# A conv and scan kernel on one core: all stores of the main loop move from SyncE's queue to ScalarE's, and SyncE's loads change places

## The chip, the cores and the metric

One core of one Trainium2 chip runs the whole kernel. The metric is the device time in microseconds (us) of one launch; a kernel is run several times and the median is taken. The core has five engines that run side by side and meet only at semaphores: TensorE (PE; its weight loads are PEld), VectorE (DVE), ScalarE (ACT), GpSimd (POOL) and SyncE (SP). The 16 DMA engines move data between HBM and SBUF. An engine starts a transfer by an instruction in its own order (SPq and ACTq in the rows); an instruction that waits holds up all that stand behind it on that engine.

## The reference

The input x is [8, 96, 96, 256] in float32: eight images of 96 by 96 positions (L = 9216) with 256 channels.

```
h      = layernorm(x) * ln_g + ln_b
xg     = h @ w_in + b_in                    # 256 -> 512
x_in, gate = split(xg);  gate = sigmoid(gate)
u      = silu(depthwise_conv3x3(x_in) + conv_b)
y_row  = bid(u in row order);  y_col = bid(u in column order)
y      = 0.5 * (y_row + y_col) * gate
out    = x + y @ w_out + b_out

bid(s) = 0.5 * (scan(s) + reversed scan of reversed s)
scan(s): r[t] = cumsum(s*b / a^t);  r * a^t * c + s * d    # per channel
```

The scan runs along the whole image, 9216 positions, so the gated output of an image needs the finished scans of that image.

## The kernel before, in words

**Units and periods.** 256 channels are two halves of 128 partitions (k = 0, 1), so eight images make 16 units. The main loop has 16 periods n = 0 to 15 of 12 steps s each. In period n VectorE scans unit n (an image half held in `slot[par]`, par = n % 2), along columns (in `u_col`) and along rows, forwards and backwards, and leaves the sums in the same slot. At the same time ScalarE and TensorE make the conv of unit n+1 into the other slot, `slot[1 - par]`; TensorE projects tiles of 384 positions ("x jobs") for the conv input of later images; and from period 2 on it makes the gate of tiles of an earlier image and the output ("g jobs"). A unit's sums don't stay in SBUF: they go to HBM (`scan_scratch`, `s_d`), in six pieces of 1536 columns (768 KB), and come back tile by tile as `sg`. The conv input goes through HBM as well (`xin_scratch`), from the tile `xs`.

**One step, by engine.** TensorE: transpose `xn_g` into `ps_g` (L589), transpose `xa` into `ps_x` (L589), conv plane 0 (L616), project the gate (L595), conv plane 1, project the conv input (L595), output projection (L626, L628). ScalarE, in this order: evict `xt_g` (L780), evict `xt_x` (L787), SiLU of the step before's plane 1, in steps 8 to 11 copies of rows (L754), tanh of the gate (L805), SiLU of plane 0 (L742), normalise `xa` (L719), store the output tile (L761), normalise `xn_g` (L719), evict `xs` (L823), in steps 7 to 11 more copies of rows. VectorE: two scans, residual add (L1125), adds, two scans, gated product `sg` (L1131), statistics (L1041, L1046), adds.

**SyncE's order in a step** (L499 to L549): the conv input's planes for a later step (`load_conv_input`); in step 0 the first piece of the sums (`store_sums(0)`); `sg` (L520); `xa` (L386); the store of `xs` of the step before (L355); table chunk 0 (`load_tab(0)`, L506); the gate's tile `xg` (L391); in steps 0 to 4 the sums' piece s+1 (L482); table chunk 1.

**What ties them at the boundary of two periods.** After its last add of a period VectorE clears `state` (L1199), which counts up `s_ready`: all sums of the unit stand in their slot. The first piece's store waits for it. Two things wait for a piece to have landed (`s_stored[r]`): the SiLU that overwrites the slot (L740 for even steps below 6, the first in step 0; L790 for the rest), in every period with stores, and, in even periods only (`par == 0`), the load of `sg` in steps 0, 4 and 8 (L517), since there the sums read back are those stored just now. Stores of sums happen in periods 1 to 14. The two waits:

```
518   wait_alone(sp, s_stored[s // 4], n * 16)       # par == 0 and s in (0, 4, 8), ahead of the sg load
741   wait_alone(act, s_stored[s // 2], n * 16)      # s even and < 6, plane 0: ahead of the SiLU
```

The order of each engine is written out by hand, the same in all periods but for the cases at both ends.

Of the kernel before, what the change touches and what calls it, by code (L numbers as in the profile page):

```python
# [79 lines left out]
def conv_seq_kernel(nc, x, ln_g, ln_b, w_in, b_in, conv_w, conv_b, a_logit, ssm_b, ssm_c, ssm_d,  # L80
# [6 lines left out]
    PER_UNIT = QUARTERS * STEPS  # L87
# [8 lines left out]
    PIECES = HALF  # L96
    PIECE = L // PIECES
    RING = 6 * PER_UNIT
    UNITS = KH * IMAGES
# [25 lines left out]
    with ctx:  # L125
# [111 lines left out]
        s_ready = sem("s_ready")  # L237
# [22 lines left out]
        def wait_alone(eng, s, value):  # L260


            eng.wait_ge(s, value)
            if not isinstance(value, int):
                eng.sem_inc(passed, 1)
# [4 lines left out]
        def has_x(n, s, more=0):  # L270

            return x_job(n, s) + more < ALL_JOBS
# [55 lines left out]
        def s_image(n, par):  # L328

            return (n - par) // 2 - 1 + par  # L330
# [15 lines left out]
        def store_conv_input(eng, n, par, s):  # L346

            wait_alone(eng, x_out, finished(x_job(n, s)))
            if x_job(n, s) >= JOBS:
                eng.dma_start(z_d[x_job(n, s) - JOBS], xs[:, :, :, :, :].rearrange("p k a r w -> p (k a r w)")  # L350
                              ).then_inc(xin_stored, 16)
                return
            job = LEAD - IMAGE_JOBS + par * PER_UNIT + s
            image = (n - par) // 2 + (1 + job // IMAGE_JOBS)
            eng.dma_start(xin_rows(image, job % IMAGE_JOBS),  # L355
                          xs[:, :, :, :, :].rearrange("p k a r w -> p (k a) (r w)")).then_inc(xin_stored, 16)
# [21 lines left out]
        def _(sp):  # L378
# [10 lines left out]
            def load_xg(g, r):  # L389

                sp.dma_start(xg[r][:, :, :], x_t[bass.ds(g, 1)].rearrange("o p i d -> (o p) i d")  # L391
                             ).then_inc(xg_loaded[r], 16)
# [81 lines left out]

            def period(n, par, x=False, conv=False, scan=False, gate=False):
                static = isinstance(n, int)
                def store_sums(r):

                    if r == 0:
                        wait_alone(sp, s_ready, n)  # L480
                    lo, hi = PIECE * r, PIECE * (r + 1)
                    sp.dma_start(s_d[s_image(n, par), 1 - par, :, lo:hi], slotf[1 - par][:, lo:hi]  # L482
                                 ).then_inc(s_stored[r], 16)

                def load_conv_input(s, e):

                    following = s == PER_UNIT - 1
                    c = 0 if following else s + 1
                    fresh = (par == 0) if following else (par == 1)
                    image = (n - par) // 2 + (1 if following else par)  # L490
                    last = min(2 * c + 2, IMAGE_JOBS - 1)
                    if fresh and not (static and image * IMAGE_JOBS + last < LEAD):
                        wait_alone(sp, xin_stored, xin_count(image * IMAGE_JOBS + last))
                    wait_alone(sp, conv_done, plane_done(2 * ((n + 1) * PER_UNIT + s) - 1))
                    load_rows(image, par if following else 1 - par, c, 1 - e)

                storing = (scan or gate) and (not static or 1 <= n <= UNITS - 2)

                def step(s, e):  # L499
                    def load_tab(k):  # L500
                        i = s * 2 + (2 + k)
                        whose = par if i < 2 * PER_UNIT else 1 - par
                        if static and n == UNITS - 1 and i >= 2 * PER_UNIT:
                            return
                        wait_alone(sp, scan_b, n * (2 * PER_UNIT) + (i + 1))
                        sp.dma_start(tab[:, k, :], tab_d[whose, :, i % PER_UNIT * CH:(i % PER_UNIT + 1) * CH]  # L506
                                     ).then_inc(tab_loaded[k], 16)

                    if scan and static and n == 0 and s == 0:
                        load_tab(0)  # L510
                    if conv and s < PER_UNIT - 1 or s == PER_UNIT - 1 and (not static or n <= UNITS - 3):
                        load_conv_input(s, e)
                    if storing and s == 0:
                        store_sums(0)
                    if gate:
                        g = g_job(n, s)
                        if par == 0 and s in (0, 4, 8):  # L517
                            wait_alone(sp, s_stored[s // 4], n * 16)
                        wait_alone(sp, o_proj, before(g))
                        sp.dma_start(sg[:, :, :],  # L520
                                     s_d[g_image(n, par)][:, :, bass.ds((s + par * PER_UNIT) * JOB, JOB)]
                                     .rearrange("k p t -> p k t")).then_inc(sg_loaded, 16)
                    if x and has_x(n, s, 2):
                        g = x_job(n, s)
                        wait_alone(sp, x_turned, finished(g))
                        load_x(g + 2, e)
                    if x and has_x(n, s, -1) and not (static and n == 0 and s == 0):
                        if s == 0:
                            store_conv_input(sp, n - 1, 1 - par, PER_UNIT - 1)
                        else:  # L530
                            store_conv_input(sp, n, par, s - 1)

                    if scan and not (static and n == 0 and s == 0):
                        load_tab(0)
                    if gate:
                        g = g_job(n, s) + 1
                        if not static or n > 2 or s > 1:
                            wait_alone(sp, o_stored[(s + 1) % 3], ((n - 2) * (PER_UNIT // 3) + (s + 1) // 3) * 16)
                        load_xg(g, (s + 1) % 3)
                    if n == UNITS - 1 and s < 6:  # L540
                        load_gate(s)
                    if storing and s < PIECES - 1:
                        store_sums(s + 1)
                    if scan:
                        load_tab(1)
                    if n == UNITS - 1 and s == 10:
                        sp.wait_ge(u_col_read, UNITS * PER_UNIT)
                        for r in range(3):
                            load_tiles(r)  # L549
                if gate and static and n == 2:  # L550
                    load_xg(0, 0)
                run_steps(step)
                if gate and par == 0:
                    for r in range(PIECES // 2, PIECES):
                        wait_alone(sp, s_stored[r], n * 16)
# [146 lines left out]
        def _(act):  # L702
# [61 lines left out]
            def period(n, par, x=False, conv=False, scan=False, gate=False):  # L764
# [5 lines left out]
                if gate and static and n == 2:  # L770
                    norm_g(2, 0)

                def step(s, e):
                    fixed = isinstance(s, int)
                    gx, gg = x_job(n, s), g_job(n, s)
# [25 lines left out]
                    if gate:  # L801

                        act.wait_ge(g_proj, finished(gg))
                        for j in range(KH):
                            ins = act.activation(ps_g[:, j, 0:JOB], ps_g[:, j, 0:JOB], ACT.Tanh,  # L805
                                                 bias=hbg_c[:, j:j + 1], scale=0.5)
                        ins.then_inc(g_act, 1)
                    if conv and s < PER_UNIT - 1:
                        silu(n, 1 - par, s, 0)
                    if x and has_x(n, s, 1):  # L810
# [5 lines left out]
                    if x and has_x(n, s):  # L816
                        act.wait_ge(x_proj, finished(gx))
                        act.wait_ge(xin_stored, xin_count(gx - 1))
                        for j in range(KH) if gx >= JOBS else ():
                            ins = act.activation(xs[:, j, :, :, :].rearrange("p a r w -> p (a r w)"), ps_x[:, j, 0:JOB],  # L820
                                                 ACT.Tanh, bias=hbg_c[:, j:j + 1], scale=0.5)
                        for j in range(KH) if gx < JOBS else ():
                            ins = act.activation(xs[:, j, :, :, :],  # L823
                                                 ps_x[:, j, 0:JOB].rearrange("p (r a w) -> p a r w", a=2, w=WW),
                                                 ACT.Identity, bias=bx_c[:, j:j + 1])
                        ins.then_inc(x_out, 1)
                    if conv:
                        for c in LATE.get(s, ()):
                            copy_rows(n, 1 - par, c, scan)
# [469 lines left out]
```

## Time and profile before

| | before |
|---|---|
| median of 3 runs | 3006.23 us (3004.13 to 3006.29) |
| profiled execution, its own time | 2996.27 us |
| its span | 2994.5 us |
| PE busy | 2764.9 us, 92% |
| DVE busy | 2777.0 us, 93% |
| ACT busy | 1867.2 us, 62% |
| mean granted TensorE clock | 0.981 of full speed |
| DMA packets' time, SyncE's queue (q1) | 80.8% of 16 engines' span |
| the same, ScalarE's queue (q10) | 6.5% |

The profile is of one execution, and the time of the runs is about 10 us above it. In the table the busy times are of the whole span; the first 560 us (set-up and two periods without a gate) and the last 230 are less full than the middle.

### The profile page before, as it was taken

The page shows a single profiled execution, that of the slowest core. Times are in us where ns is not written, and L with a number is a line of the kernel's source. Part 1 is how long each engine was busy: PE and PEld are TensorE (multiplying, and loading weights), DVE is VectorE, ACT ScalarE, POOL GpSimd, SP SyncE. Part 2 cuts the span into 40 slices and gives each one's busy share as a digit, 9 for nine tenths or more (in the row PEclk, how much of TensorE's full clock was granted, in tenths as well). Part 3 has the DMA queues.
Part 4 walks back from the last instruction along what each step waited for, and adds up shares of the span by engine and source line. Part 5 has one row for each costly group of instructions (what it writes and reads, how often), then busy time and mean ns, then how long its engine had stood idle before and what let it go on. Part 6 is the DMA issues. An engine that isn't in the chain of part 4 may idle for free.

```text
span 2994.5 us, 48703 instructions
## 1 busy us (share of the span) xinstructions
PE 2764.9 (92%) x17480; PEld 1623.8 (54%) x17480; DVE 2777.0 (93%) x3280; ACT 1867.2 (62%) x3226; POOL 1211.9 (40%) x1157
## 2 busy tenths in 40 slices
PE   4887767999999999999999999999999999999869
PEld 3443323555556555555555555555655555555548
DVE  7549999999999999999999999999999999889995
ACT  5653536576666757667675766667575766758620
POOL 4325656353433535364453546355353433111100
PEclk9998897999999999999999999999999999999999
DMA  5977787989899898989989898998989899897767
GB/s 150 312 206 190 217 226 210 290 248 306 247 280 272 258 299 244 300 246 289 272 250 305 241 313 243 280 283 265 294 239 304 246 294 274 274 286 231 253 207 272
DMA packets 427952, 779.68 MB, mean 260 GB/s; under 512 B 42816, under 2 KB 282944, under 8 KB 427712
## 3 DMA queue, kind: packets, MB, share of 16 engines
q1 hardware_dynamic: 398832, 700.27, 80.8%
q10 hardware_dynamic: 28880, 76.30, 6.5%
q8 instruction: 140, 2.29, 0.3%
q14 instruction: 100, 0.82, 0.1%
HBM read 539.71 MB, written 236.72 MB: 259 GB/s over the span
## 4 chain that ended last, share of the span: by engine, by line
issue 43%; POOL 32%; PE 15%; DVE 7%; DMA 2%; ACT 1%; SPq 0%; POOLq 0%; ACTq 0%; DVEq 0%
POOL ln_x L911 10%; POOL lt L906 6%; POOL ln_x L913 6%; POOL lt L907 5%; PE ps_o L628 4%; PE ps_c L616 4%; POOL ln_gt L926 3%; PE ps_g L595 3%; PE ps_x L595 2%; POOL ln_ring L916 2%; PE ps_g L628 1%; DVE hs L1101 1%; DVE hs L1064 1%; DMA xg<-in_x_dram 1%; DVE hs L1083 1%
## 5 line engine op out<-in xcount | busy, mean ns | idle before, releaser
L616 PE MATMUL ps_c<-cb,wc 128*32 128x380 f32 (+1 forms) x9216 | 833.5, 498 | 23.3 <-ACT slot L742 16.6
L906 POOL TENSOR_SCALAR lt<-mv 128x3 f32<-128x3 f32 x192 | 212.3, 1106 | 1288.1 <-DVE mv L1046 1288.1
L595 PE MATMUL ps_x<-xt_x,w_in_sb 128*128 128x384 f32 x1616 | 575.6, 499 | 0.0
L628 PE MATMUL ps_o<-w_out_sb,sg 128*128 128x256 f32 x2016 | 538.7, 399 | 0.0
L616 PEld LDWEIGHTS ps_c<-cb,wc 128*32 128x32 f32 x9216 | 267.0, 111 | 474.5 <-issue 435.7
L595 PE MATMUL ps_g<-xt_g,w_in_sb 128*128 128x384 f32 x1344 | 478.4, 499 | 9.9 <-ACT xt_g L780 9.9
L628 PEld LDWEIGHTS ps_o<-w_out_sb,sg 128*128 128x128 f32 x2016 | 434.6, 256 | 72.0 <-issue 31.6
L595 PEld LDWEIGHTS ps_x<-xt_x,w_in_sb 128*128 128x128 f32 x1616 | 294.4, 191 | 272.7 <-issue 108.1
L719 ACT ACTIVATE xa<-xa,ln_x 128x256 f32<-128x256 f32 x606 | 320.0, 600 | 145.9 <-POOL ln_ring L916 145.8
L805 ACT ACTIVATE ps_g<-ps_g,more 128x384 f32<-128x384 f32 x336 | 172.9, 553 | 364.8 <-PE ps_g L595 364.8
L595 PEld LDWEIGHTS ps_g<-xt_g,w_in_sb 128*128 128x128 f32 x1344 | 241.5, 189 | 243.0 <-issue 95.2
L719 ACT ACTIVATE xn_g<-xg,ln_gt 128x256 f32<-128x256 f32 x504 | 266.5, 594 | 164.3 <-issue 161.6
L780 ACT ACTIVATE xt_g<-ps_g,cols 128x384 f32<-128x384 f32 x336 | 207.3, 668 | 243.8 <-PE ps_g L589 243.2
L911 POOL TENSOR_TENSOR ln_x<-lt,mhalf 128x3 f32<-128x3 f32 x192 | 350.0, 1823 | 16.4 <-ACT xa L719 0.4
L754 ACT ACTIVATE u_col<-slot 128x768 f32<-128x768 f32 x192 | 293.6, 1584 | 0.0
L1101 DVE TENSOR_TENSOR hs<-hs,u_col 128x768 f32<-128x768 f32 x192 | 280.7, 1509 | 0.0
L926 POOL COPY ln_gt<-ln_ring 128x6 f32<-128x6 f32 x168 | 128.9, 767 | 324.1 <-ACT xn_g L719 324.1
L742 ACT ACTIVATE slot<-ps_c,cols 128x384 f32<-128x384 f32 x384 | 222.1, 589 | 22.5 <-PE ps_c L616 14.9
L1131 DVE SCALAR_TENSOR_TENSOR sg<-ps_g,sg 128x768 f32<-128x768 f32 x168 | 159.8, 951 | 65.2 <-ACT ps_g L805 59.7
L787 ACT ACTIVATE xt_x<-ps_x,cols 128x384 f32<-128x384 f32 x328 | 202.3, 673 | 0.2
L1041 DVE BATCH_NORM_STATS2 bst<-xa 128x6 f32<-128x256 f32 x534 | 190.7, 415 | 6.4 <-DMA xa<-in_x_dram 6.4
L913 POOL TENSOR_TENSOR ln_x<-lt,ln_x 128x3 f32<-128x3 f32 x192 | 189.4, 986 | 15.0
(111 smaller groups left out, 3948.1 us busy)
## 6 DMA issues: line engine op xcount, KB each, us to landing
cb<-xin_scratch SPq DMA_DIRECT2D x768, 192.0 KB, 5.4
tab<-ratio_scratch SPq DMA_DIRECT2D x384, 384.0 KB, 5.6
xa<-in_x_dram SPq DMA_DIRECT2D x204, 384.0 KB, 5.0
xg<-in_x_dram SPq DMA_DIRECT2D x183, 384.0 KB, 6.4
xin_scratch<-xs SPq DMA_DIRECT2D x178, 384.0 KB, 5.8
out_dram<-xg ACTq DMA_DIRECT2D x169, 384.0 KB, 5.5
scan_scratch<-slot SPq DMA_DIRECT2D x84, 768.0 KB, 8.3
sg<-scan_scratch SPq DMA_DIRECT2D x168, 384.0 KB, 4.2
```

The costliest lines, as they stand in the source:

```text
L595: ins = pe.matmul(ps_t[:, j, 0:JOB], w_in_sb[:, k, first + j * P:first + (j + 1) * P], src[:, k, :], start=(k == 0), stop=(k == KH - 1))
L616: ins = pe.matmul(acc[b][WIDE * g:WIDE * (g + 1), :, lo:hi], wc[:, j, g, dw + 1, b, :], cb[e][:, g, :, lo + dw:hi + dw], start=(dw == 0), ...
L628: ins = pe.matmul(o, parts[k].rearrange("c (p i) -> c i p", i=TILES)[:, t, :], w_out_sb[:, k, :], start=False, stop=(k == KH - 1))
L719: ins = act.activation(dst[:, t, :], src[:, t, :], ACT.Identity, bias=numbers[:, TILES + t:TILES + t + 1], scale=numbers[:, t:t + 1])
L742: ins = act.activation(slotc[j][:, bass.ds(s, 1), :, b, :].rearrange("p o m w -> p (o m) w"), acc[b][:, :, :], ACT.Silu, bias=cb_c[:, j:j ...
L754: act.activation(u_col[:, :, c * CR:(c + 1) * CR].rearrange("p w r -> p r w"), slot[j][:, c * CR:(c + 1) * CR, :], ACT.Copy).then_inc(ucol ...
L780: ins = act.activation(xt_g[:, k, :], ps_g[:, k, 0:JOB], ACT.Identity, bias=b_c[:, k:k + 1], scale=g_c[:, k:k + 1])
L906: pool.tensor_scalar(lt[:, 0, :], mv[:, :, 1], 1.0, LN_EPS, ALU.mult, ALU.add).then_inc(ln_step, 1)
L911: pool.tensor_tensor(ln_x[e][:, 0:TILES], lt[:, 0, :], mhalf[:, :], ALU.pow).then_inc(ln_step, 1)
L913: pool.tensor_tensor(ln_x[e][:, TILES:2 * TILES], lt[:, 1, :], ln_x[e][:, 0:TILES], ALU.mult).then_inc(ln_step, 1)
L926: pool.tensor_copy(ln_gt[:, :], ln_ring[:, g % RING, :]).then_inc(ln_copied, 1)
L1101: dve.tensor_tensor(rows, rows, turned, ALU.add).then_inc(u_col_read, 1)
```

## The change

SyncE's `store_sums` and its use of `store_conv_input` are gone. ScalarE now issues, in step 0, the sums' pieces 0 and 1 behind tanh and ahead of the SiLU of plane 0; in steps 1 to 4 piece s+1 at the end of the step; and in every step with an x job the store of `xs` directly behind its eviction, in the same step. On SyncE the gate's tile `xg` is loaded ahead of table chunk 0. The waits for landed pieces (L518, L741) stay where they are. The prologue and the tail are not touched.

```diff
@@ SyncE
-                def store_sums(r):
-                    if r == 0:
-                        wait_alone(sp, s_ready, n)
-                    lo, hi = PIECE * r, PIECE * (r + 1)
-                    sp.dma_start(s_d[s_image(n, par), 1 - par, :, lo:hi], slotf[1 - par][:, lo:hi]
-                                 ).then_inc(s_stored[r], 16)
...
-                    if storing and s == 0:
-                        store_sums(0)
                     if gate:
                         g = g_job(n, s)
...
                         load_x(g + 2, e)
-                    if x and has_x(n, s, -1) and not (static and n == 0 and s == 0):
-                        if s == 0:
-                            store_conv_input(sp, n - 1, 1 - par, PER_UNIT - 1)
-                        else:
-                            store_conv_input(sp, n, par, s - 1)
-
-                    if scan and not (static and n == 0 and s == 0):
-                        load_tab(0)
                     if gate:
                         g = g_job(n, s) + 1
...
                         load_xg(g, (s + 1) % 3)
+                    if scan and not (static and n == 0 and s == 0):
+                        load_tab(0)
...
-                    if storing and s < PIECES - 1:
-                        store_sums(s + 1)
@@ ScalarE
+                def store_sums(r):
+                    act.wait_ge(s_ready, n)
+                    lo, hi = PIECE * r, PIECE * (r + 1)
+                    act.dma_start(s_d[s_image(n, par), 1 - par, :, lo:hi], slotf[1 - par][:, lo:hi]
+                                  ).then_inc(s_stored[r], 16)
+
+                storing = 1 <= n <= UNITS - 2
...
                             ins = act.activation(ps_g[:, j, 0:JOB], ps_g[:, j, 0:JOB], ACT.Tanh,
                                                  bias=hbg_c[:, j:j + 1], scale=0.5)
                         ins.then_inc(g_act, 1)
+                    if storing and s == 0:
+                        store_sums(0)
+                        store_sums(1)
                     if conv and s < PER_UNIT - 1:
                         silu(n, 1 - par, s, 0)
...
                                                  ACT.Identity, bias=bx_c[:, j:j + 1])
                         ins.then_inc(x_out, 1)
+                        store_conv_input(act, n, par, s)
+                    if storing and 0 < s < PIECES - 1:
+                        store_sums(s + 1)
                     if conv:
                         for c in LATE.get(s, ()):
                             copy_rows(n, 1 - par, c, scan)
```

## Rows read from the trace of the kernel before

**Rows 1.** Windows, step 3 of period 9: length, busy PE PEld DVE ACT POOL, PEclk, DMA, GB/s

```profile
1755.31:1769.56 14.25, 14.25 (x95) 8.52 (x94) 14.08 (x20) 8.50 (x17) 4.49 (x9) 1.00 1.04 309
```

**Rows 2.** Waits, 560 to 2500 us: who for whom, us in total, times, longest

```profile
DVE sg L1131 <- ACT ps_g L805: 36.5, 56, 2.1
PE ps_o L626 <- DVE sg L1131: 20.8, 23, 1.4
PE ps_g L589 <- ACT xn_g L719: 14.0, 12, 2.8
DVE sg L1131 <- DMA sg<-scan_scratch: 4.0, 4, 2.0
```

**Rows 3.** Timeline, boundary into period 8: start, length, engine, line, operation, [idle before]

```profile
1552.07 0.06 DVE L1199 MEMSET state<- 128x2 f32 x1
1552.15 0.34 SPq L482 DMA_DIRECT2D scan_scratch<-slot  x1
1556.96 1.03 ACT L805 ACTIVATE ps_g<-ps_g,more 128x384 f32<-128x384 f32 x2 [3.13 <-PE ps_g L595]
1557.37 0.38 SPq L520 DMA_DIRECT2D sg<-scan_scratch  x1
1557.91 0.58 ACT L742 ACTIVATE slot<-ps_c,cols 128x384 f32<-128x384 f32 x1
...
1561.80 0.96 DVE L1131 SCALAR_TENSOR_TENSOR sg<-ps_g,sg 128x768 f32<-128x768 f32 x1 [1.97 <-DMA sg<-scan_scratch]
...
1562.82 0.28 PE L626 MATMUL ps_o<-bo,ones 128*128 128x256 bf16 x1 [1.06 <-DVE sg L1131]
...
1566.10 1.59 ACT L719 ACTIVATE xn_g<-xg,ln_gt 128x256 f32<-128x256 f32 x3 [6.14 <-issue]
...
1567.73 0.87 PE L589 MATMUL ps_g<-ident,xn_g 128*128 128x128 f32 x6 [1.64 <-ACT xn_g L719]
```

**Rows 4.** Timeline, boundary into period 9

```profile
1726.81 0.06 DVE L1199 MEMSET state<- 128x2 f32 x1
...
1731.70 0.56 ACT L805 ACTIVATE ps_g<-ps_g,more 128x384 f32<-128x384 f32 x1 [3.13 <-PE ps_g L595]
1731.88 0.34 ACTq L761 DMA_DIRECT2D out_dram<-xg  x1
...
1734.49 0.94 DVE L1131 SCALAR_TENSOR_TENSOR sg<-ps_g,sg 128x768 f32<-128x768 f32 x1
...
1739.86 0.88 PE L589 MATMUL ps_g<-ident,xn_g 128*128 128x128 f32 x6 [0.25 <-ACT xn_g L719]
```

**Rows 5.** Timeline, boundary into period 10: first sums store, and the sg load behind it

```profile
1899.10 0.34 SPq L482 DMA_DIRECT2D scan_scratch<-slot  x1
1902.35 0.38 SPq L520 DMA_DIRECT2D sg<-scan_scratch  x1
```

**Rows 6.** Timeline and window behind the boundary into period 4

```profile
870.81 1.48 PE L589 MATMUL ps_g<-ident,xn_g 128*128 128x128 f32 x6 [2.80 <-ACT xn_g L719]
...
871.21:873.21 2.00, 2.00 (x12) 1.96 (x10) 2.00 (x3) 1.36 (x4) 0.48 (x1) 0.50 1.07 188
```

**Rows 7.** Timeline, tanh and gated product of step 0 in periods 2 and 14

```profile
516.13 1.03 ACT L805 ACTIVATE ps_g<-ps_g,more 128x384 f32<-128x384 f32 x2 [4.87 <-PE ps_g L595]
517.19 0.96 DVE L1131 SCALAR_TENSOR_TENSOR sg<-ps_g,sg 128x768 f32<-128x768 f32 x1 [5.44 <-ACT ps_g L805]
...
2595.72 0.56 ACT L805 ACTIVATE ps_g<-ps_g,more 128x384 f32<-128x384 f32 x1 [3.13 <-PE ps_g L595]
...
2597.93 0.94 DVE L1131 SCALAR_TENSOR_TENSOR sg<-ps_g,sg 128x768 f32<-128x768 f32 x1
```

**Rows 8.** Timeline, step 9 to 10 of period 7, behind two copies of rows

```profile
1523.53 1.21 ACT L780 ACTIVATE xt_g<-ps_g,cols 128x384 f32<-128x384 f32 x2
...
1524.25 0.53 SPq L355 DMA_DIRECT2D xin_scratch<-xs  x1
...
1525.81 2.85 PE L595 MATMUL ps_g<-xt_g,w_in_sb 128*128 128x384 f32 x8
```

More of the change, by code:

```diff
@@ L495, in load_conv_input @@
                     load_rows(image, par if following else 1 - par, c, 1 - e)
-                storing = (scan or gate) and (not static or 1 <= n <= UNITS - 2)
                 def step(s, e):
```

## The prediction

> **What bounds the kernel now.** I read the windows view first, then the waits, then the timelines of the boundaries between periods. The sixteen periods are the kernel: twelve steps each. One step in the full part is 14.25 us of matmuls on TensorE, laid end to end [rows 1]. From 560 to 2500 us the whole list of TensorE's waits comes to about 39 us in 1940, and two rows hold most of it: 20.8 us for VectorE's gated product `sg` and 14.0 us for ScalarE's normalised tile `xn_g` [rows 2]. VectorE waits almost as little: 36.5 us for ScalarE's tanh and 4.0 us, in 4 events, for the load of `sg` [rows 2]. So both engines are full, neither has more than about 2% to give, and a stall of either of some us is a loss unless the other's slack takes it up. The DMA engines are full too in the first half of a period: in the third step of period 9 their share is 1.04, beside a TensorE that is busy 14.25 us of 14.25 [rows 1]. SyncE's queue is no bound: each step it waits for others.
>
> Where do the waits sit? At the boundary between two periods. I call M the moment at which VectorE clears `state`, which releases the stores of the sums. Going into period 8, M is 1552.07. SyncE issues the first piece at 1552.15; its next issue, the load of `sg`, comes at 1557.37, when that piece has landed (an even period waits for it before it reads the sums back). The `sg` product follows at 1561.80 after 1.97 us of waiting [rows 3]. Going into period 9 there is no such wait: the product runs at 1734.49, which is M+7.7, and did not wait [rows 4].
>
> **The change, part by part.**
>
> *1. First pieces of the sums: from SyncE at M+0.1 to ScalarE behind tanh.* This carries the forecast. The new place is behind both tanh instructions of step 0. Tanh starts at M+4.9, at 1556.96 with M 1552.07, and at 1731.70 with M 1726.81 [rows 3, 4]; it waits for TensorE's gate projection, so the store can't leave earlier. ScalarE's sequencer runs ahead of its engine (an output store was issued 0.18 us after the tanh began, with a second tanh still to run [rows 4]), so I take 0.1 us to the issue. The store then needs 4.3 us to land: the two rows I show are 5.2 (1552.15 to 1557.37) [rows 3] and 3.2 (1899.10 to 1902.35) [rows 5]. Then 0.1 to SyncE's issue of `sg`, whose wait has stayed where it was, and 4.4 for the load (1557.37 to 1561.80 [rows 3]) plus 0.4 that I add because the second piece, 768 KB, now leaves directly behind the first and is in flight beside it. Sum: `sg` is ready at tanh + 9.3, which is M+14.2. Bounds: 3.2 and 4.0 give tanh + 7.4; 5.2 and 6.0 give tanh + 11.4.
>
> What of it is on the path: VectorE's product could have started at M+7.7 [rows 4]. It now waits 6.5 us in each even period, where it waited 4.0/5 = 0.8 on average over the five into periods 4, 6, 8, 10, 12 [rows 2]. VectorE's slack is 36.5 us over some 11 periods, 3.3 each; part of it lies behind the steps in which TensorE already waits for VectorE (23 times [rows 2]), so I let it hide 1.3 (bounds 0 and 3.3). Net 6.5 - 0.8 - 1.3 = 4.4 us, five times: 22 us.
>
> TensorE's own count agrees in size. Its output projection began at 1562.82 after 1.06 us of waiting, so it was ready for it at M+9.7 [rows 3]; it would now start at M+14.2+0.96+0.1 = M+15.3, an idle time of 5.6 us. The matmuls are 3.1 us, so its next transposes start at M+18.4 against M+15.7 in period 8 [rows 3]: plus 2.7. The granted clock adds to that: after an idle time of 2.80 us the six transposes took 1.48 us [rows 6], where the same six took 0.87 in period 8 [rows 3], and the window behind shows a granted clock of 0.50, the lower level of 1.2 GHz [rows 6]. Six matmuls cost 0.6; I estimate 2 us for an idle time twice as long. So 2.7 without and 4.7 with the clock: TensorE alone asks for no more than VectorE does, and the two run beside each other, so they aren't added.
>
> Period 2 and period 14 have their tanh elsewhere. Period 2: tanh at 516.13, so `sg` at 525.4, against a product that ran at 517.19 [rows 7]: 8.2 - 1.3 = 6.9 us. Period 14: tanh 2595.72, so 2605.0 against 2597.93 [rows 7]: 7.1 - 1.3 = 5.8 us. Seven even boundaries: 22 + 6.9 + 5.8 = 34.7 us.
>
> *2. ScalarE's own wait for the same store.* The SiLU of step 0 writes into the piece being stored, and waits for its landing in every storing period, odd ones too. Before, it ran at 1557.91, just behind tanh, the store having landed [rows 3]. Now it stands, and everything behind it on ScalarE stands: the norm of `xa`, the output store, the norm of `xg`, the eviction of `xs`. In an odd period: store issued 1731.8, landed 1736.1, SiLU 0.5, three norms of `xa` 1.5, three of `xg` 1.59: done at 1739.7. TensorE's transposes of that tile began at 1739.86 after 0.25 of waiting [rows 4]. Nothing, then; at a landing of 5.2 it is plus 0.7, at 3.2 minus 0.3. In even periods it is hidden: `xn_g` was written from 1566.10 on [rows 3], and TensorE now comes at M+18.4 = 1570.5 at the earliest. I take 0 for the six odd ones (bounds -2 and +5 in all), and 0 for period 1, where nothing is gated yet.
>
> *3. The other pieces and the conv input's store on ScalarE.* Each step gains one store behind the eviction, for whose end the sequencer waits; 0.53 us to issue [rows 8]. Steps 1 to 4 gain a sums store too. In light steps ScalarE then waits 2 to 3 us for TensorE, which hides about 1.1. The tight place is where two copies of rows follow: `xt_g` ends 1523.53+1.21 = 1524.74 and TensorE takes it at 1525.81 [rows 8], so 1.07 of cover against about 0.7 of delay. 0 us; if an issue took over 1 us there it would be 0.3 per step, in three steps of 14 periods, 12 us at worst. What stood behind the store on SyncE gains its 0.5 us, at a queue that waits for others anyway: 0. The conv input lands some 3 us earlier, and no wait names it as late: 0.
>
> *4. Gate tile ahead of the table chunk.* In an odd boundary the `xg` load no longer stands behind M; it would have given back the 0.25 us above, were it not for part 2. The table chunk goes out behind one more issue of under 1 us. In even boundaries both now stand behind `sg`: the chunk leaves at about M+11 and VectorE, itself late, wants it at about M+17.6. I take 0 (bounds 0 and +1 seven times).
>
> The DMA engines are the same 16, and full after a boundary [rows 1]. The Trainium skill, "DMA: Bandwidth & Descriptors", section "Issuing engines are not separate DMA queues", says that issuing from several engines at once saves only the sequencer's time, usually small beside the transfer. By that rule parts 3 and 4 gain nothing but 0.5 us of issue per step, and the sum stays as it is.
>
> Sum against the profiled execution: 2996.27 + 34.7 = 3031. The median of the runs is 3006.23, 10 us above the profiled one, so the prediction for the median is 3041.
>
> **The rivals.**
>
> *A. Faster: loads freed from stores.* The stores leave SyncE's queue, so loads in the full stretch don't stand behind 768 KB pieces and land sooner, the first sums load included. It can give at most what TensorE waits for at the boundaries: 14.0 us [rows 2], so 2992 against the profiled time, 3002 with part of part 1 eaten; I name 2995. For: share 1.04 [rows 1]. Against: what delays `sg` is a semaphore, not a queue. It decides only if `sg` is ready before about M+8, and the store is not even issued before M+5. The same page, section "Queues, rings and completion order", has each DMA engine take turns between the queue rows with work; that is the rule behind this rival.
>
> *B. Same: slack takes it.* If `sg` is ready at tanh + 6 (M+10.9) and VectorE's whole 3.3 us of slack lies ahead of TensorE's need, then 3.2 - 0.8 - 3.3 is below nothing: 3006. It needs landings below any of rows 3 and 5.
>
> *C. Much slower.* The store and `sg` land late because the burst collects (tanh + 11.4 and more), the slack hides nothing, the clock's 2 us come on top, odd periods lose 0.7 and the tight steps 12 us: 7 x (6.4 + 2) + 4 + 12 = 75 us, 3081.
>
> **How the numbers follow.** Forecast 0.63, C 0.13, A 0.13, B 0.11. The likeliest has its own range from its bounds: 7 x (tanh + 7.4, all else equal) is 35 - 13 = 22, less 2: 3026; with tanh + 11.4, 35 + 14 + 5 = 54: 3060. To hold 8 in 10 the range takes B in and the near side of C: 3004 to 3065; left out are A and the far part of C. A measurement tells about 0.2%, 6 us, from no change. Faster by more: A, 0.13. Within: B less a little, 0.09. Slower: 0.78.
>
> **What would show it.** In the profile after: the first sums store on ScalarE's queue 0.1 us behind tanh; the `sg` issue at M+9.4 in even periods; a row "VectorE `sg` waited for the DMA of `sg`" of some 45 us over seven events instead of 4.0; even periods 4 to 5 us longer than now (174.7 in period 8 from 1552.07 to 1726.81 [rows 3, 4]), odd ones unchanged at the 0.5 us level; a half clock behind the boundaries. The forecast is wrong if `sg` is ready before M+11, if even and odd periods change alike, or if steps 1 to 11 change at all.

## The result, and the profile after

The changed kernel takes 3028.16 us (median, 3027.27 to 3031.18), beside 3005.18 for the kernel before: a ratio of 1.0091, 95% interval 1.0078 to 1.0104. It is 27 us slower by the ratio. The forecast was 3041, with a range from 3004 to 3065. The profiled execution is 32 us above the one of before (spans 3026.7 and 2994.5). The profiled execution of before lies 9 us below its median, that of after at its own; the counts below are between the two profiled executions, so they come to more than the medians do.

The length of a period is the distance between two clearings of `state`. In both traces I took all of them; in us:

| periods | before | after | difference | forecast |
|---|---|---|---|---|
| 2 | 177.7 | 184.5 | +6.8 | +6.9 |
| 4, 6, 8, 10, 12 together | 874.5 | 892.3 | +17.8 | +22 |
| 14 | 170.0 | 176.2 | +6.2 | +5.8 |
| 3, 5, 7, 9, 11 together | 863.0 | 865.0 | +2.0 | 0 for 3 to 13 |
| 13 | 169.4 | 168.5 | -0.9 | |
| 1 and 15 | 303.1 | 304.1 | +1.0 | |

The seven even ones hold 30.8 us of the 32, the odd ones of 3 to 13 together 1.1. The medians differ by less (23 us, 27 by the ratio), and which periods the other executions of the kernel before spend their 9 us in isn't known: only profiled executions show periods. The timeline of the kernel after, at the boundary into period 8, is the counterpart of [rows 3] (start, length, engine, line, operation; L794 is the tanh, L722 the SiLU, L1126 the gated product, L606 the output projection, L569 the transposes):

```profile
1562.03 0.06 DVE L1194 MEMSET state<- 128x2 f32 x1
...
1566.93 0.56 ACT L794 ACTIVATE ps_g<-ps_g,more 128x384 f32<-128x384 f32 x1 [2.51 <-PE ps_g L575]
1566.94 0.82 ACTq L757 DMA_DIRECT2D scan_scratch<-slot  x2
...
1570.26 0.38 SPq L508 DMA_DIRECT2D sg<-scan_scratch  x1
1570.33 0.58 ACT L722 ACTIVATE slot<-ps_c,cols 128x384 f32<-128x384 f32 x1 [2.37 <-DMA scan_scratch<-slot]
...
1575.73 0.96 DVE L1126 SCALAR_TENSOR_TENSOR sg<-ps_g,sg 128x768 f32<-128x768 f32 x1 [5.71 <-DMA sg<-scan_scratch]
1576.75 0.39 PE L606 MATMUL ps_o<-bo,ones 128*128 128x256 bf16 x1 [5.02 <-DVE sg L1126]
...
1582.48 0.86 PE L569 MATMUL ps_g<-ident,xn_g 128*128 128x128 f32 x6
```

With M = 1562.03: tanh at M+4.90, both stores issued at M+4.91, before the tanh has done its work. The load of `sg` follows at M+8.23, within 0.1 us of the SiLU; both had waited for the same landing, 3.3 us after the issue. The product starts at M+13.7, 5.47 us after its load was issued, having waited 5.71; TensorE stood for 5.02 us. Before, the same product ran at M+9.7 in this period and at M+7.7 where it had no wait [rows 3, 4]. The other even boundaries from 4 to 12 look alike: the landing takes 3.3 us in each, and the product starts 5.1 to 5.6 us after its load was issued.

The windows on the same stretch of the kernel after (length, busy PE, PEld, DVE, ACT, POOL, granted clock, DMA share, GB/s) show what the idle time leads to: the granted clock is at 0.50, the level of 1.2 GHz, while the output projection runs.

```profile
1575.50:1577.50 2.00, 0.75 (x3) 0.66 (x4) 1.52 (x3) 0.00 (x0) 0.00 (x0) 0.56 1.04 418
1577.50:1579.50 2.00, 2.00 (x7) 1.46 (x6) 1.90 (x7) 1.59 (x4) 0.89 (x2) 0.50 1.06 346
1579.50:1581.50 2.00, 2.00 (x6) 1.46 (x6) 2.00 (x2) 0.93 (x2) 1.92 (x2) 0.50 1.08 218
```

From the projection's first matmul to the transposes behind it are 5.73 us here and were 4.91 less 1.64 of idle time, 3.27, in [rows 3]: the low clock takes 2.5 us of TensorE in this period. It is the dearest one. Over the five from 4 to 12 the same stretch takes 4.4 to 5.7 us, 5.1 in the mean, against 3.1 where nothing is waited for, so some 2 us. The page of the profile gives the mean clock as 0.973, against 0.981.

The waits between 560 and 2500 us, to set beside [rows 2] (who for whom, us in total, times, longest):

```profile
PE ps_o L606 <- DVE sg L1126: 44.5, 27, 5.1
DVE sg L1126 <- ACT ps_g L794: 29.8, 45, 2.3
DVE sg L1126 <- DMA sg<-scan_scratch: 28.3, 5, 5.8
PE ps_g L569 <- ACT xn_g L699: 3.1, 3, 2.0
```

The wait for the load of `sg` went from 4.0 to 28.3 us in five events, and TensorE's wait for that product from 20.8 to 44.5. But one row went the other way: TensorE's waits for `xn_g` fell from 14.0 to 3.1. The loss is a sum of a larger loss and a gain that I had not forecast. In the five even periods from 4 to 12 the transposes of `xn_g` in step 1 start 4.7 us later than before in the mean (M+19.8, before M+15.0), and the rest of the period, from there to the next clearing, is 1.2 us shorter.

At the boundary into period 9, an odd one, the counterpart of [rows 4] in the kernel after:

```profile
1741.35 0.06 DVE L1194 MEMSET state<- 128x2 f32 x1
1741.80 0.44 SPq L391 DMA_DIRECT2D xg<-in_x_dram  x1
...
1746.25 0.82 ACTq L757 DMA_DIRECT2D scan_scratch<-slot  x2
...
1752.54 0.58 ACT L722 ACTIVATE slot<-ps_c,cols 128x384 f32<-128x384 f32 x1 [5.27 <-DMA scan_scratch<-slot]
...
1754.50 1.57 ACT L699 ACTIVATE xn_g<-xg,ln_gt 128x256 f32<-128x256 f32 x3
1756.12 1.10 PE L569 MATMUL ps_g<-ident,xn_g 128*128 128x128 f32 x6 [1.97 <-ACT xn_g L699]
```

Here no load waits for the store, but ScalarE does: its SiLU stands 5.27 us until a landing 6.2 us after the issue, the norm of `xg` comes behind it though `xg` was loaded long ago, and TensorE loses 1.97 us. This is the worst of the odd boundaries (period 9 is 3.0 us longer than before); in most the landing is quicker.

### The profile page after: what moved, and what is told of

Its sections match the earlier page's. It is cut to its first block, busy times and chain, and to the rows that moved or that the text cites. A ratio compares the mean times of both kernels' runs of the same rounds, so it can differ in the third digit from the quotient of the medians.

```text
span 3026.7 us, 48703 instructions
## 1 busy us (share of the span) xinstructions
PE 2776.1 (92%) x17480; PEld 1631.2 (54%) x17480; DVE 2775.8 (92%) x3280; ACT 1869.0 (62%) x3226; POOL 1160.0 (38%) x1157
## 4 chain that ended last, share of the span: by engine, by line
PE 60%; DVE 22%; DMA 8%; issue 6%; ACT 4%; SPq 0%; ACTq 0%; DVEq 0%
PE ps_c L596 16%; PE ps_o L608 14%; PE ps_g L575 11%; PE ps_x L575 10%; DVE hs L1096 5%; PE ps_g L569 3%; DMA sg<-scan_scratch 3%; DVE hs L1078 3%; DVE hs L1059 3%; PE ps_x L569 3%; DMA xg<-in_x_dram 2%; PE ps_o L606 2%; DMA scan_scratch<-slot 2%; DVE slot L1078 2%; DVE slot L1059 2%
## 5 line engine op out<-in xcount | busy, mean ns | idle before, releaser
L608 PE MATMUL ps_o<-w_out_sb,sg 128*128 128x256 f32 x2016 | 551.7, 406 | 0.0
L794 ACT ACTIVATE ps_g<-ps_g,more 128x384 f32<-128x384 f32 x336 | 172.9, 553 | 350.0 <-PE ps_g L575 350.0
L722 ACT ACTIVATE slot<-ps_c,cols 128x384 f32<-128x384 f32 x384 | 221.7, 587 | 65.2 <-DMA scan_scratch<-slot 48.0
L1126 DVE SCALAR_TENSOR_TENSOR sg<-ps_g,sg 128x768 f32<-128x768 f32 x168 | 159.1, 947 | 96.8 <-DMA sg<-scan_scratch 48.5
L921 POOL COPY ln_gt<-ln_ring 128x6 f32<-128x6 f32 x168 | 109.6, 653 | 324.8 <-ACT xn_g L699 324.8
L606 PE MATMUL ps_o<-bo,ones 128*128 128x256 bf16 x540 | 151.3, 280 | 86.3 <-DVE sg L1126 84.3
```

The lines of the kernel that those rows point to most:

```text
L606: pe.matmul(o, ones3[:, :], bo3[:, :], start=True, stop=False)
L608: ins = pe.matmul(o, parts[k].rearrange("c (p i) -> c i p", i=TILES)[:, t, :], w_out_sb[:, k, :], start=False, stop=(k == KH - 1))
L722: ins = act.activation(slotc[j][:, bass.ds(s, 1), :, b, :].rearrange("p o m w -> p (o m) w"), acc[b][:, :, :], ACT.Silu, bias=cb_c[:, j:j ...
```

## The experiments

All are medians of several runs; "before" is the kernel before run on the same chip in the same session, and each ratio is with that. The changed kernel's 3028.16 is from a session of its own, and the kernel before had medians from 3001.91 to 3005.18 in the four sessions, so a distance from 3028.16 is uncertain by some 3 us. Lengths of periods are of the one profiled execution of each kernel.

**The sums ahead of tanh.** The theory is the moment: the first piece leaves at M+4.9 instead of M+0.1.

```diff
                         ins.then_inc(x_evac, 1)
+                    if storing and s == 0:
+                        store_sums(0)
+                        store_sums(1)
...
                         ins.then_inc(g_act, 1)
-                    if storing and s == 0:
-                        store_sums(0)
-                        store_sums(1)
```

> The changed kernel with one thing moved: on ScalarE the sums' pieces 0 and 1 are issued behind the eviction of xt_x, ahead of tanh, instead of behind it. Theory (the loss is the first piece leaving at M+4.9 instead of M+0.1): the sg load of even periods is issued at about M+5 instead of M+8.2, the even periods fall from 177 to 179 us back to 174 to 175, the one into period 2 from 184.5 to 178, and the time is within 6 us of the kernel before, 3000 to 3010. Rival (a store on ScalarE's queue costs by itself, through issue time in order or through the two queues sharing the DMA engines): it stays above 3018.

Measured: 2981.18 us, ratio 0.9930 (0.9916 to 0.9944). The loss is gone, and 21 us more. The timeline, boundary into period 8:

```profile
1541.20 0.06 DVE L1194 MEMSET state<- 128x2 f32 x1
1541.29 0.82 ACTq L757 DMA_DIRECT2D scan_scratch<-slot  x2
1546.01 0.38 SPq L508 DMA_DIRECT2D sg<-scan_scratch  x1
...
1546.95 0.47 SPq L391 DMA_DIRECT2D xg<-in_x_dram  x1
...
1549.89 0.96 DVE L1126 SCALAR_TENSOR_TENSOR sg<-ps_g,sg 128x768 f32<-128x768 f32 x1 [0.71 <-DMA sg<-scan_scratch]
...
1554.49 0.88 PE L569 MATMUL ps_g<-ident,xn_g 128*128 128x128 f32 x6 [0.30 <-ACT xn_g L699]
```

Same queue, same count of stores; only the place in ScalarE's order differs, and the store is back at M+0.1, the `sg` load at M+4.8. The even periods from 4 to 12 take 860.7 us in all (before 874.5, after 892.3). The expected span, 3000 to 3010, was missed by 19 us at its lower end: something else in the change helps, and shows once the loss is out. The next three take the change apart.

**Each part alone, on the kernel before.**

```diff
# conv input store only
-                    if x and has_x(n, s, -1) and not (static and n == 0 and s == 0):
...                  # on SyncE
+                        store_conv_input(act, n, par, s)
# sums only: store_sums on ScalarE, 0 and 1 behind tanh, s + 1 at the end of steps 1 to 4
# gate tile first only
-                    if scan and not (static and n == 0 and s == 0):
-                        load_tab(0)
...
                         load_xg(g, (s + 1) % 3)
+                    if scan and not (static and n == 0 and s == 0):
+                        load_tab(0)
```

> The kernel before with only the conv input's store moved to ScalarE, behind its eviction. Theory: about 0.7 us of ScalarE per step, hidden in its idle time before the next eviction; periods as before, total -3 to +3 us. Rival (ScalarE's order is tight in steps 7 to 11 and TensorE waits for xt_g there): +5 to +12 us, and a wait of TensorE for xt_g at L595 that grows from 0.7 us.

> The kernel before with only the sums' stores moved to ScalarE, piece 0 and 1 behind tanh; the conv input's store and the load order stay. Theory: the whole loss is here, +20 to +32 us, in the even periods. Rival (the loss needs the conv input's stores beside them): under +12.

> The kernel before with only SyncE's order changed, the gate tile xg ahead of table chunk 0. Theory: at a boundary xg lands some 0.6 us earlier, TensorE's 14 us of waits for xn_g shrink by 0.5 us per period at most, total 0 to -7 us. Rival (the table chunk then comes late and VectorE waits for it): +3 to +10, with waits of VectorE's scans for the table.

| alone | median, us | ratio (95%) |
|---|---|---|
| conv input's store on ScalarE | 2987.52 | 0.9948 (0.9935 to 0.9960) |
| sums on ScalarE behind tanh | 3037.80 | 1.0123 (1.0104 to 1.0142) |
| gate tile ahead of the table chunk | 2983.93 | 0.9939 (0.9927 to 0.9952) |

The sums alone cost 36 us against 3002.09 before, a little over the upper end of what I expected of them. The other two gain 15 and 18, where I had expected nothing, or 7 at most. The waits of TensorE for `xn_g` say how. With the conv input's store moved:

```profile
PE ps_g L583 <- ACT xn_g L713: 6.2, 6, 1.8
DVE sg L1126 <- ACT ps_g L799: 25.8, 41, 1.4
```

and with the gate tile first:

```profile
PE ps_g L589 <- ACT xn_g L719: 7.7, 5, 2.1
DVE sg L1131 <- ACT ps_g L805: 24.8, 37, 1.4
```

14.0 us before [rows 2]. Each edit takes one transfer of 384 KB out from ahead of the gate tile on SyncE's queue. In a boundary the tile's load is the last to land of what step 1 needs. The profile gives no releaser for that wait of ScalarE's ("issue" in [rows 3]), but the landings do: into period 8 the load was issued at 1560.06 and landed 6.0 us later, and the norm began at 1566.10. In all ten boundaries into periods 3 to 12, in the kernel before and in the run with the gate tile first, the norm begins within about 0.1 us of that landing. In the kernel before, TensorE waits for nothing where the norm begins by M+10.9, 0.79 us where it begins at M+11.97 and 2.80 where at M+13.97: behind M+11 each microsecond is one of TensorE's. With either small edit the five odd boundaries have no such wait any more (the norm begins at M+8.8 to M+10.9); the even ones keep 0.8 to 2.1 us. In the run with the gate tile first it is issued 1.5 us behind `sg`, with the conv input's store but not the table chunk ahead of it; in the kernel before it was 2.7 us behind `sg`. The rows of that run at the boundary into period 8:

```profile
1549.03 0.38 SPq L520 DMA_DIRECT2D sg<-scan_scratch  x1
...
1550.54 1.05 SPq L391 DMA_DIRECT2D xg<-in_x_dram  x1
...
1556.79 1.59 ACT L719 ACTIVATE xn_g<-xg,ln_gt 128x256 f32<-128x256 f32 x3 [4.47 <-issue]
...
1558.43 0.87 PE L589 MATMUL ps_g<-ident,xn_g 128*128 128x128 f32 x6 [1.20 <-ACT xn_g L719]
```

The waits that shrank (7.8 and 6.3 us of `xn_g` between 560 and 2500 us) are to be set beside the profiled executions, whose spans of 2985.8 and 2985.6 us are 8.7 and 8.9 under that of before: most of the gain. The 15 and 18 of the medians are larger, since the profiled execution of before was a quick one and that with the gate tile first a slow one, 3.5 us above its median; what the other executions of before lose more of is not shown. The late table chunk is there, but small: with the gate tile first VectorE waits 5.4 us for it in all, 1.3 before.

**Do the two gains add in the changed kernel?** Their sum and the loss would be 36 - 15 - 18 = 3, and the change cost 27. So I put each back into the changed kernel.

```diff
# old load order: load_tab(0) ahead of load_xg again
# conv store on SyncE: store_conv_input(sp, ...) of the step before, as in the kernel before
```

> The changed kernel with SyncE's old load order, table chunk 0 ahead of the gate tile. Alone, the new order brought the kernel before 18 us. Theory (both small edits win by landing the gate tile of step 0 earlier, and one is enough, since the sum over both can't pass TensorE's 14 us of waits for xn_g): 0 to +4 against 3028. Rival (they add): +10 or more.

> The changed kernel with the conv input's store back on SyncE, so that the sums on ScalarE and the new load order are left. The same theory: 0 to +4 against 3028, since the new load order is still there. Rival (they add): +10 or more.

With the old load order 3035.80 (ratio 1.0106, 1.0087 to 1.0126), 7.6 us above the changed kernel by the medians and 5 by the ratios; with the conv input's store on SyncE 3028.48 (1.0084, 1.0068 to 1.0100), the same as the changed kernel. So in the changed kernel the load order gives back 5 to 8 us, a little more than the 4 that "one is enough" allowed and less than the 10 of its rival, though the intervals of the two ratios overlap; and the conv store nothing. In even periods `xn_g` is hidden: TensorE comes late for it anyway (1582.48 above shows no wait). Only the odd periods are left to gain in, and with the old order the five odd ones of 3 to 11 took 869.7 against 865.0. The way is another than in the kernel before: in both runs the gate tile has landed by the time ScalarE comes to its norm, and the norm of `xg` begins 2.0 us behind the SiLU that waits for the first piece. With the old order that SiLU runs 5.3 to 5.8 us after the store's issue in all five; in the changed kernel, where the gate tile's load leaves at M+0.45 instead of M+4.1, 4.3 us after it in three of them, 5.3 and 6.3 in the others. The waits of TensorE in that run, beside 3.1 for the changed kernel:

```profile
PE ps_g L569 <- ACT xn_g L699: 7.7, 6, 1.6
```

**Is it SyncE's wait or ScalarE's?** Both engines wait for the same landing. In this run the even periods from 4 on read the sums of the image before the right one, and SyncE has no wait for pieces there.

```diff
-                        if par == 0 and s in (0, 4, 8):
+                        if n == 2 and s in (0, 4, 8):
...
-                                     s_d[g_image(n, par)][:, :, bass.ds(
+                                     s_d[g_image(n, par) - (1 if par == 0 and n > 2 else 0)][:, :, bass.ds(
```

> The changed kernel, but in even periods from 4 on the gate reads the sums of the image before the right one, so SyncE needs no wait for a piece; it leaves out nothing else, and its output is not the reference's. The waits of ScalarE's SiLU for the landed piece stay. Theory (the loss is SyncE's wait, not ScalarE's): periods 4 to 14 fall to 171.3 to 173, period 2 stays at 184 to 185; total 3028 - 33 = 2995, -28 to -38. Rival (ScalarE, held by its own SiLU's wait, sets the boundary): even periods stay above 175 and the time above 3012.

Measured: 2988.52, 40 us under the changed kernel, 2 more than the end of what I gave. The even periods from 4 to 12 took 861.3 us together (after 892.3), period 14 169.9, period 2 still 184.6. ScalarE's wait is still there:

```profile
ACT slot L722 <- DMA scan_scratch<-slot: 40.1, 11, 5.3
```

It is 34.7 us in the changed kernel. So the loss in even periods is SyncE's wait for the piece, and not ScalarE's. What ScalarE's own wait costs can't be read from this run: its odd periods from 3 to 11 take 868.5 us, where the kernel before had 863.0, but 4.4 of these 5.5 us are in period 5 alone, half of them behind step 1, and the profiled execution is the slowest of the seven (2999.01 us).

**Is it the moment or the queue?** The kernel before, every store on SyncE, the first piece held in even periods until tanh has run.

```diff
                     if r == 0:
+                        if gate and par == 0:
+                            sp.wait_ge(g_act, finished(g_job(n, 0)))
                         wait_alone(sp, s_ready, n)
```

> The kernel before, all stores on SyncE, but in even periods the first piece is held until tanh of step 0 has run (tanh's end instead of its issue, so about 1 us later than in the changed kernel). Theory (the moment counts and not the queue): even periods lose as much as in the run with the sums alone moved, +32 to +42 us against the kernel before. Rival (the ring of ScalarE's queue, shared engine time, is part of it): under +20.

Measured: 3032.64, ratio 1.0099 (1.0084 to 1.0115), 31 us over the 3001.91 beside it; a microsecond short of the theory's span, far from the rival's. The even periods from 4 to 12: 895.0, with the sums alone on ScalarE 893.8. The first piece leaves at M+5.9 here, behind both tanh instructions, and the product of period 8 runs at M+13.6, where the changed kernel had M+13.7. The queue that a store stands on is not what costs in the even periods. The odd periods are the other half of the comparison. Here they are as before (3 to 11: 862.8), since nothing is held in them; with the sums alone on ScalarE they took 867.3, and TensorE's transposes of `xn_g` in step 1 start 1.0 us later in the mean. That is what ScalarE's own wait costs: about 1 us per odd period.

**What the second piece costs.**

```diff
                     if storing and s == 0:
                         store_sums(0)
-                        store_sums(1)
...
-                    if storing and 0 < s < PIECES - 1:
+                    if storing and s < PIECES - 1:
                         store_sums(s + 1)
```

> The changed kernel with the sums' piece 1 issued at the end of step 0 instead of directly behind piece 0. Theory: the sg load of even periods takes 5.1 to 5.5 us because piece 1 is in flight beside it; without it 4.4, so each even period loses 0.7 to 1 us less: -5 to -7 us against the changed kernel's 3028. Rival (the other loads behind sg set its landing, or the lost time is not in the load): within 3 us of 3028.

Measured: 3017.35, ratio 1.0053 (1.0041 to 1.0066), 11 us under the changed kernel; I had said 5 to 7. The timeline, boundary into period 8:

```profile
1564.60 0.38 SPq L508 DMA_DIRECT2D sg<-scan_scratch  x1
...
1568.96 0.96 DVE L1125 SCALAR_TENSOR_TENSOR sg<-ps_g,sg 128x768 f32<-128x768 f32 x1 [4.56 <-DMA sg<-scan_scratch]
```

From the load's issue to the product are 4.36 us instead of 5.47. Over the five even boundaries from 4 to 12 it is 4.4 to 4.7 instead of 5.1 to 5.6, so 0.9 us each, and the seven even periods are 9 us shorter in all. The odd periods from 3 to 11 gain another 4 (860.8); the first piece lands 0.3 us sooner in them in the mean, which TensorE's transposes in step 1 show with 1.4 us in all, and the rest I can't place. The Trainium skill, "DMA: Bandwidth & Descriptors", section "Queues, rings and completion order", says that a DMA engine with work on several queue rows takes turns between them. The 0.9 us agree with it: a store on ScalarE's queue, issued 3.3 us ahead of a load on SyncE's, still slows that load.

**The best of them.** Pieces ahead of tanh, the second at the end of step 0.

> The run with pieces ahead of tanh, and piece 1 at the end of step 0 besides. Theory: sg in even periods still waits 3.5 us in four of them, for want of an earlier landing; with piece 1 out of its way that shrinks by 2 us or so: 0 to -4 against that run's 2981. Rival: piece 1, moved into the full stretch of steps 1 and 2, makes the loads there late: +2 to +6.

Measured: 2979.41, ratio 0.9922 (0.9910 to 0.9935), 1.8 us under the run with both pieces ahead of tanh, which is within the scatter of either. So neither the theory nor its rival is decided by the time. The periods speak against the theory's reason: the even ones from 4 to 12 took 863.6 us, 2.9 more than with both pieces ahead of tanh, and VectorE's wait for the load of `sg` stayed (3.7 us, 3.5 in that run); it is the odd ones that fell, from 860.8 to 856.5. The run beats both kernels: 23 us under the kernel before, 49 under the changed one. Its odd periods from 3 to 11 stand at 171.3 us each, 0.3 above twelve steps of 14.25; what is left is in period 2, in the even boundaries (171.7 to 173.5), and in the steps where TensorE waits for VectorE.

## Why the prediction was right, and where it missed

*Part 1, the first piece behind tanh.* Right in mechanism and near in size: 34.7 us forecast for the even periods, 30.8 measured between the profiled executions; period 2 6.9 and 6.8, period 14 5.8 and 6.2. By the medians the whole change costs 23 to 27, so this sum was 7 to 12 too high, and the forecast of 3041 lies 13 above the measured median; that the profiled pair agrees better owes something to the quick profiled execution of before. The terms of the sum were off in both directions. The issue comes 0.01 us behind the tanh's start, not 0.1. The store landed in 3.3 us, not 4.3, at the low end of my bounds. The load took 5.47 us, not 4.8: I allowed 0.4 for the second piece and it is 0.9 in the mean. `sg` was ready at tanh + 8.8 instead of + 9.3. The 0.8 that I took off for the wait of before was 4.0 us spread over five periods, but only two of its four events lie at these boundaries, 1.97 and 0.58 us, so 0.5. TensorE's count came out: its transposes in step 1 start 4.7 us later, as worked out, with the low clock at some 2 us in it. The period grows by 3.6 only, as it gets 1.2 us back behind step 1. That VectorE's slack hides 1.3 us no run tests, and "4.4 us, five times" is near the 3.6 partly by that luck. By the prediction's own sign, "if steps 1 to 11 change at all", this 1.2 us is a miss.

*Part 2, ScalarE's own wait.* "Nothing", with bounds of -2 and +5 in all. The odd periods moved by +1.1 in sum, inside the bounds, but as a sum of two: 4.5 us lost in 3 to 11, by the sums alone on ScalarE beside the piece held on SyncE (867.3 and 862.8), and some given back, as the load order takes the changed kernel from 869.7 to 865.0 there. The step took a landing of 4.3; in three of these periods it was 4.2, in period 5 5.2 and in period 9 6.2.

*Parts 3 and 4, the conv input's store and the gate tile, each at 0.* These are the steps that failed. Alone they bring 15 and 18 us, and in the changed kernel the load order still 5 to 8. The costs that I looked for there, issue time on ScalarE and a late table chunk, are small: TensorE's waits for `xt_g` went from 0.7 to 1.2 us with the conv input's store moved (those of its weight loads from 2.1 to 8.7), VectorE's for the table from 1.3 to 5.4 with the gate tile first. What I left out is the gain. The step priced what goes ahead of the gate tile by the one boundary whose row I had shown, 0.25 us [rows 4], while the row that sums it up over all boundaries, 14.0 us, stood in [rows 2]. And "a queue that waits for others anyway: 0" holds for SyncE as a whole but not at the boundary, where it has five transfers to issue at once and the last of them is the one that TensorE needs. The prediction drew its nothing also from the Trainium skill, "DMA: Bandwidth & Descriptors", section "Issuing engines are not separate DMA queues", by which issuing from several engines saves only the sequencer's time, usually little beside the transfer. Here moving one store of 0.53 us of issue per step brought 15 us, and the measurement decides.

*The slower outcome.* It was given 0.78 and came. Rival A gave -14 us for the same row of waits and failed in the changed kernel, because `sg` comes first. Where the first piece leaves at M+0.1 the time is as low as it said and lower, but its reason, loads freed from the 768 KB stores, no run tests alone: no kernel with only the sums moved and the first piece at M+0.1 was run, and the gate tile's order brings 18 us with every store on SyncE.

## What to carry to other kernels

A store that another engine's load waits for must not be placed behind an instruction that has a wait of its own; look at when the line would be reached, not only at which queue has room. Moved to the spot just ahead of that wait, the same stores on the same queue turned the change's +27 us into -21. And where a queue issues several transfers in one burst, put the one first whose landing the full engine waits for: that was worth 18 us here, with no instruction added.

## What the runs showed of the hardware

In the changed kernel a store on ScalarE's queue was issued 0.01 us after the start of the activation ahead of it, which ran for 0.56 us: the issue doesn't wait for the engine to finish. The first 768 KB store of a period landed there in 3.3 us in all even boundaries, where no load was in flight, and as fast in the run without a second such store behind it; in the odd ones, with loads beside it, it took 4.2 to 6.2 us. From the issue of a 384 KB load to the product that waits for it were 4.4 to 4.7 us behind one such store, and 5.1 to 5.6 beside a second.
